# Scan exponents of a state-space layer: row-tiled matmuls, a select on GpSimd, and another order of the work

## The diff under test

The exponents D of a step come from four matmuls instead of ten. The contraction has 64 rows, at rows 0 to 63 for token chunks 0 and 1 and at rows 64 to 127 for chunks 2 and 3: six rows meet rows of ones, three more carry the other side, and 31 rows carry a staircase mask that covers what lies above the diagonal in blocks of four. The rows come from DRAM with eight small transfers for four steps. What the staircase leaves above the diagonal is set to zero after the exponential, by an `affine_select` of 128 x 1024 on GpSimd, which takes turns with the state product. VectorE's product M is moved from two per even step to one per step, one step before its use, and on TensorE the second exponent group of a pair is placed ahead of the z projection instead of behind it.

```diff
-    c.partT = al("partT", [96, 2 * 512], BF16)
-    c.partS = al("partS", [96, 2 * 512], BF16)
+    c.dl = al("dl", [128, 2 * 1024], BF16)
+    c.dr = al("dr", [128, 2 * 2048], BF16)
...
+def sp_a_parts(c, e, g):
+
+    m, hg, b = g // 4, g % 4, g % 2
+    if g >= 2:
+        e.wait_ge(c.a.D.sem, 4 * g - 4)
+    half = 128 * 384
+    for q in range(4):
+        rt, at = q // 2, b * 8 + q % 2 * 4
+        src = bass.AP(c.part_h.tensor, (2 * m + 1) * half + (q * 32 + 8 * hg) * 384,
+                      [[128, 6], [768, 4], [1, 128]])
+        e.dma_start(c.dl[64 * rt:64 * rt + 6, at * 128:(at + 4) * 128].rearrange(
+            "p (k t) -> p k t", k=4), src).then_inc(c.s["ad%d" % b], 16)
+        src = bass.AP(c.part_h.tensor, 2 * m * half + (q * 32 + 8 * hg) * 384,
+                      [[128, 3], [384, 8], [1, 128]])
+        e.dma_start(c.dr[64 * rt + 6:64 * rt + 9, at * 256:(at + 4) * 256].rearrange(
+            "p (h t) -> p h t", h=8), src).then_inc(c.s["ad%d" % b], 16)
 
 
...
+def pool_a_select(c, e, n, zero):
+
+    e.wait_ge(c.a.E.sem, n + 1)
+    M = v3(c.M[:, (n % 3) * 1024:(n % 3 + 1) * 1024], 8)
+    c.a.mk.up(e.affine_select(M, M, pattern=[[0, 8], [1, 128]], compare_op=ALU.is_ge, fill=zero, base=0,
+                              channel_multiplier=-1))
+
+
+def pool_a_tmp(c, e, i):
+
+    m, hg, q = i // 16, i // 4 % 4, i % 4
+    if i % 16 == 0:
+        e.wait_ge(c.s["at"], 16 * (m + 1))
+    if i >= 1:
+        e.wait_ge(c.a.S.sem, i)
+    c.a.tmp.up(e.tensor_mul(
+        v3(c.tmpS[:, (i % 2) * 512:(i % 2 + 1) * 512], 8, 64),
+        v3(c.Sst[:, hg * 512:(hg + 1) * 512], 8, 64),
+        colrep(c.tab, (m % 2) * 384 + 256 + q * 32 + hg * 8, 8)))
+
+
 def pool_a(c, e):
 
     s = c.s
     c.a.zero.up(e.memset(c.Sst, 0.0))
     c.a.zero.up(e.memset(c.Sstb, 0.0))
+    c.a.zero.up(e.memset(c.dl, 0.0))
+    c.a.zero.up(e.memset(c.dr, 0.0))
+    e.wait_ge(c.a.zero.sem, 4)
+    ones, low, neg = c.c_ones, c.c_mask01, c.c_maskb
+    for rt in range(2):
+        p0 = 64 * rt
+        e.dma_start(c.dl[p0 + 6:p0 + 9, :].rearrange("p (k t) -> p k t", t=128),
+                    bass.AP(ones.tensor, ones.offset, [[128, 3], [0, 16], [1, 128]])).then_inc(s["ac"], 16)
+        for hh in range(2):
+            e.dma_start(c.dr[p0 + 3 * hh:p0 + 3 * hh + 3, :].rearrange(
+                "p (k h t) -> p k h t", h=2, t=128)[:, :, hh, :],
+                bass.AP(ones.tensor, ones.offset, [[128, 3], [0, 16], [1, 128]])).then_inc(s["ac"], 16)
+        e.dma_start(c.dl[p0 + 32:p0 + 63, 0:128],
+                    bass.AP(low.tensor, low.offset + 4 * 128, [[4 * 128, 31], [1, 128]])).then_inc(s["am"], 16)
+        e.dma_start(c.dr[p0 + 32:p0 + 63, 0:128],
+                    bass.AP(neg.tensor, neg.offset + 4 * 128, [[4 * 128, 31], [1, 128]])).then_inc(s["am"], 16)
+    e.wait_ge(s["am"], 4 * 16)
+    for rt in range(2):
+        p0 = 64 * rt
+        for tile, n in ((c.dl, 16), (c.dr, 32)):
+            first = tile[p0 + 32:p0 + 64, 0:128]
+            c.a.zero.up(e.tensor_copy(v3(tile[p0 + 32:p0 + 64, 128:n * 128], n - 1), rep_mid(first, n - 1)))
...
-    e.wait_ge(c.a.zero.sem, 2)
-    for i in range(NB):
-        m, hg, q = i // 16, i // 4 % 4, i % 4
-        if i % 16 == 0:
-            e.wait_ge(s["at"], 112 * (m + 1))
-        if i >= 1:
-            e.wait_ge(c.a.S.sem, i)
-        if i >= 8 and i % 2 == 0 and (i - 8) // 2 < len(later):
-            sem, dst, src = later[(i - 8) // 2]
-            e.dma_start(dst, src).then_inc(s[sem], 16)
-        c.a.tmp.up(e.tensor_mul(
-            v3(c.tmpS[:, (i % 2) * 512:(i % 2 + 1) * 512], 8, 64),
-            v3(c.Sst[:, hg * 512:(hg + 1) * 512], 8, 64),
-            colrep(c.tab, (m % 2) * 384 + 256 + q * 32 + hg * 8, 8)))
+    e.wait_ge(c.a.zero.sem, 8)
+    zero = e.to_reg(0.0)
+    for b in range(-16, NB, 2):
+        for j in range(2):
+            if 0 <= b + 2 + j < NB:
+                pool_a_select(c, e, b + 2 + j, zero)
+            i = b + 6 + j
+            if 0 <= i < NB:
+                if i >= 8 and i % 2 == 0 and (i - 8) // 2 < len(later):
+                    sem, dst, src = later[(i - 8) // 2]
+                    e.dma_start(dst, src).then_inc(s[sem], 16)
+                pool_a_tmp(c, e, i)
...
 def pe_a_D(c, e, n):
 
-
-    m, c2 = n // 16, n % 16
-    bb = (m % 2) * 512
-    e.wait_ge(c.s["at"], 112 * (m + 1))
+    c2, g = n % 16, n // 4
+    if n == 0:
+        e.wait_ge(c.s["ac"], 6 * 16)
+        e.wait_ge(c.a.zero.sem, 8)
+    if n % 4 == 0:
+        e.wait_ge(c.s["ad%d" % (g % 2)], 128 * (g // 2 + 1))
     if n >= 1:
         e.wait_ge(c.a.E.sem, n)
-    two = bass.AP(c.sel.tensor, c.sel.offset + 2 * c2, [list(c.sel.ap[0]), [1, 2], [0, 128]])
-    for i in range(2):
-        bank = c.pb["CD"][:, i * 512:(i + 1) * 512]
-        e.matmul(v3(bank, 4), c.idb, rep_mid(c.maskb, 4), start=True, stop=False,
-                 skip_group_check=True)
-        for j in range(2):
-            q = 2 * i + j
-            e.matmul(bank[:, j * 256:(j + 1) * 256], c.partS[:, bb + q * 128:bb + (q + 1) * 128],
-                     two, start=False, stop=False, skip_group_check=True)
-        for hh in range(2):
-            out = bass.AP(bank.tensor, bank.offset + hh * 128,
-                          [list(bank.ap[0]), [256, 2], [1, 128]])
-            ins = e.matmul(out, fbc(c.sel[:, 2 * c2 + hh:2 * c2 + hh + 1]),
-                           c.partT[:, bb + i * 256:bb + (i + 1) * 256].rearrange(
-                               "p (q t) -> p q t", q=2),
-                           start=False, stop=(hh == 1), skip_group_check=True)
+    for q in (0, 2, 1, 3):
+        rt, at = q // 2, (g % 2) * 8 + (q % 2) * 4 + c2 % 4
+        ins = e.matmul(c.pb["CD"][:, q * 256:(q + 1) * 256],
+                       c.dl[64 * rt:64 * rt + 64, at * 128:(at + 1) * 128],
+                       c.dr[64 * rt:64 * rt + 64, at * 256:(at + 1) * 256],
+                       start=True, stop=True, tile_position=(64 * rt, 0))
     c.a.D.up(ins)
 
 
...
+        if even and 0 <= b + 3 < NB:
+            pe_a_D(c, e, b + 3)
         if n < NB:
             pe_a_ip(c, e, "z", n)
         if 0 <= i < NB:
@@ -928,8 +976,6 @@
             pe_a_xT(c, e, n - 1)
         if c2 == 3 and n < NB:
             pe_a_BT(c, e, n // 16)
-        if even and 0 <= b + 3 < NB:
-            pe_a_D(c, e, b + 3)
         if c2 == 5 and n < NB:
             pe_a_G(c, e, n // 16)
         if c2 == 15 and m >= 0:
...
 def dve_a_M(c, e, n):
     m = n // 16
-    e.wait_ge(c.a.E.sem, n + 1)
+    e.wait_ge(c.a.mk.sem, n + 1)
     e.wait_ge(c.a.Gm.sem, m + 1)
     M = v3(c.M[:, (n % 3) * 1024:(n % 3 + 1) * 1024], 2, 512)
     c.a.M.up(e.tensor_mul(M, M, rep_mid(c.Gm[:, (m % 2) * 512:(m % 2 + 1) * 512], 2, 512)))
@@ -1103,8 +1149,8 @@
                 e.wait_ge(c.a.sb.sem, i)
             c.a.S.up(e.tensor_add(c.Sst[:, hg * 512:(hg + 1) * 512],
                                   c.tmpS[:, (i % 2) * 512:(i % 2 + 1) * 512], pb["K"][:, 0:512]))
-        if b % 2 == 0 and 0 <= b + 2 < NB:
-            dve_a_M(c, e, b + 2)
+        if b >= -1 and b + 1 < NB:
+            dve_a_M(c, e, b + 1)
...
                                    colrep(c.tab, (mi % 2) * 384 + q * 32 + hg * 8, 8)))
-        if b % 2 == 0 and 0 <= b + 3 < NB:
-            dve_a_M(c, e, b + 3)
         if 0 <= n - 1 < NB:
```

More of the change, by code:

```diff
@@ L135, in build_core_program @@
     c.tab_h = dint("tab_h", [NMEGA, 128, 384], F32)
-    c.part_h = dint("part_h", [NMEGA, 128, 768], BF16)
+    c.part_h = dint("part_h", [NMEGA, 2, 128, 384], BF16)
     c.wqkb_h = dint("wqkb_h", [16, 128, DM], BF16)
@@ L151, in build_core_program @@
     c.idb = al("idb", [128, 128], BF16)
-    c.mask01b = al("mask01b", [128, 128], BF16)
-    c.maskb = al("maskb", [128, 128], BF16)
     c.onesrb = al("onesrb", [1, 128], BF16)
@@ L201, in build_core_program @@
     stW.close()
-    release(c, ("z0", "a"), ("c0", "g0", "wdt", "tab0", "tab1", "part0", "part1", "an", "at", "ar0", "ar1", "as0",
+    release(c, ("z0", "a"), ("c0", "g0", "wdt", "tab0", "tab1", "part0", "part1", "an", "at", "ad0", "ad1", "ac", "am", "ar0", "ar1", "as0",
                              "as1", "st0", "st1", "wo0", "wo1")
@@ L224, in tiles_w @@
     c.woutb = al("woutb", [128, 16 * 1024], BF16)
-    c.sel = al("sel", [96, 32], BF16)
 def tiles_0(c, st):
@@ L281, in sp_0 @@
             e.wait_ge(c.z0.part.sem, 6 * g + 6)
-            e.dma_start(c.part_h[g], c.parts[:, (g % 2) * 768:(g % 2 + 1) * 768]).then_inc(s["part%d" % (g % 2)], 16)
+            e.dma_start(c.part_h[g].rearrange("a p t -> p a t"),
+                        c.parts[:, (g % 2) * 768:(g % 2 + 1) * 768].rearrange("p (a t) -> p a t", a=2)
+                        ).then_inc(s["part%d" % (g % 2)], 16)
             e.wait_ge(c.z0.tab.sem, g + 1)
@@ L292, in pool_0 @@
     s = c.s
-    for dst, src in [(c.idb, c.c_id), (c.mask01b, c.c_mask01), (c.sel, c.c_sel), (c.maskb, c.c_maskb),
-                     (c.onesrb, c.c_ones[0:1, :])]:
```

(19 more changed lines are left out.)

## What the kernel has to compute

```python
z, xBC, dt = jnp.split(zxbcdt, [D_INNER, D_INNER + CONV_DIM], axis=-1)
...
xBC = jax.nn.silu(y_conv)                      # causal convolution of 4 taps
...
dt = jax.nn.softplus(dt + dt_bias)
A = -jnp.exp(A_log)
def scan_fn(state, inp):
    dt_t, x_t, B_t, C_t = inp
    decay = jnp.exp(A[None, :] * dt_t)
    state = state * decay[:, :, None, None]
    state = state + (x_t * dt_t[:, :, None])[..., None] * B_t[:, None, None, :]
    y_t = jnp.einsum('bhpn,bn->bhp', state, C_t)
    return (state, y_t)
...
y = y + x_part * jnp.repeat(D, HEADDIM)[None, None, :]
g = y * jax.nn.silu(z)
g = g * jax.lax.rsqrt(jnp.mean(g ** 2, axis=-1, keepdims=True) + EPS) * norm_w
return jnp.einsum('bld,df->blf', g, out_proj_w)
```

## Baseline

| what | us |
|---|---|
| times of 3 runs | 3985.0, 3991.17 (median), 4234.69 |
| the profiled execution's own time | 3982.96 |
| its span (slowest core, 5) | 3981.4 |
| PE, DVE, ACT, POOL busy in the span | 3382.6, 2426.5, 2161.3, 532.6 |
| stretch 820 to 936 us of the scan: PE, DVE, ACT, POOL busy of 116 | 105.72, 91.69, 77.50, 18.88 |
| the same stretch: the three-tap convolution of VectorE (`acc`, x42) | 36.4, mean 867 ns |
| one M of VectorE at 839.41 us, with nothing of GpSimd beside it | 0.68 |
| the same stretch: DVE idle before M until ACT's exponential; ACT idle before the exponential until PE | 7.9; 4.9 |

### Its profile

How to read it: one execution, slowest core, us unless ns; L and a number is a source line. 1 busy time by engine, 2 the same in 40 slices (tenths; PEclk the granted TensorE clock), 3 DMA queues, 4 the chain that set the end, 5 groups by cost and what they waited for, 6 DMA issues and landing times.

```text
span 3981.4 us, 72079 instructions; the slowest of 8 cores (3961.7 to 3981.4 us)
## 1 busy us (share of the span) xinstructions
PE 3382.6 (85%) x21034; PEld 1465.4 (37%) x21034; DVE 2426.5 (61%) x3777; ACT 2161.3 (54%) x2743; POOL 532.6 (13%) x888
## 2 busy tenths in 40 slices
PE   3367989989989976767788989999999999999987
PEld 2223444444444542322233333333333333333333
DVE  5578686686776844666766666554555554534554
ACT  3346575575665721012243646668677677778831
POOL 0001121111111111022121211111110111000010
PEclk9589999999999998989999999999999999999989
DMA  5486334343433315545555555544544544554444
GB/s 141 149 279 195 106 91 122 112 103 105 113 108 105 81 46 168 182 153 162 172 175 175 176 185 147 191 137 164 180 169 172 187 153 166 186 186 148 169 160 169
DMA packets 214895, 606.08 MB, mean 152 GB/s; under 512 B 32128, under 2 KB 55808, under 8 KB 199552
## 3 DMA queue, kind: packets, MB, share of 16 engines
q1 hardware_dynamic: 167408, 441.67, 33.6%
q0 software_dynamic: 28688, 84.31, 7.5%
q10 hardware_dynamic: 18432, 75.51, 6.1%
HBM read 514.24 MB, written 119.01 MB: 159 GB/s over the span
## 4 chain that ended last, share of the span: by engine, by line
PE 39%; DVE 9%; issue 6%; DMA 4%; ACT 3%; DVEq 0%; POOL 0%; ACTq 0%; SPq 0%; POOLq 0%
PE pA L1757 6%; PE pT L1687 5%; PE pB L1763 5%; PE pT L1683 4%; PE pT L1670 4%; PE pEF L1732 4%; PE pT L1693 3%; PE pT L1700 3%; PE pCD L1732 2%; PE pT L1677 2%; DVE den L2016 1%; DVE xrF L1964 1%; ACT pt L1848 1%; DVE t L1929 1%; DVE ogF L1989 1%
## 5 line engine op out<-in xcount | busy, mean ns | idle before, releaser
L1848 ACT ACTIVATE pt<-pEF,ebias 128x1024 bf16<-128x1024 f32 x576 | 615.2, 1068 | 656.5 <-PE pEF L1732 510.1
L1848 ACT ACTIVATE pt<-pCD,ebias 128x1024 bf16<-128x1024 f32 (+1 forms) x576 | 584.5, 1015 | 0.0
L1757 PE MATMUL pA<-pt,vb 128*64 128x512 bf16 (+3 forms) x2304 | 434.6, 375 | 30.3 <-POOL pt L1581 24.3
L1763 PE MATMUL pB<-pt,ones 128*64 128x512 bf16 (+3 forms) x2304 | 418.2, 364 | 0.0
L1042 DVE SCALAR_TENSOR_TENSOR acc<-xs,convw_sb,acc 128x512 f32<-128x512 bf16 x384 | 326.4, 850 | 38.0 <-ACT acc L955 7.3
L1683 PE MATMUL pT<-xkF,wsm 128*128 128x512 bf16 x1024 | 266.6, 404 | 62.9 <-DVE xrF L1964 32.6
L761 PE MATMUL pB<-xnb,winm 128*128 128x512 bf16 x1088 | 261.5, 384 | 46.4 <-ACT sz L1004 38.7
L1670 PE MATMUL pT<-xn,wsm 128*128 128x512 bf16 x1024 | 261.3, 384 | 40.7 <-DVE t L1929 34.5
L761 PE MATMUL pA<-xnb,winm 128*128 128x512 bf16 x1088 | 265.7, 388 | 30.2 <-DMA xnb<-xn_h 19.6
L1693 PE MATMUL pT<-wbg,kactF 128*128 128x512 bf16 x1024 | 253.1, 385 | 42.5 <-DVE ogF L1989 32.3
L1687 PE MATMUL pT<-wbg,xrF 128*128 128x512 bf16 x1024 | 250.8, 382 | 19.0 <-ACT xn2F L1800 14.2
(11 more groups left out here) (184 smaller groups left out, 5750.3 us busy)
## 6 DMA issues: line engine op xcount, KB each, us to landing
winm<-winb_h SPq DMA_DIRECT2D x238, 256.0 KB, 2.8
xa<-x SPq DMA_DIRECT2D x96, 512.0 KB, 7.8
xb<-x SPq DMA_DIRECT2D x96, 512.0 KB, 8.2
wsm<-wkb_h SPq DMA_DIRECT2D x128, 256.0 KB, 6.8
wbg<-wrb_h SPq DMA_DIRECT2D x32, 1024.0 KB, 6.7
wbg<-wfb_h SPq DMA_DIRECT2D x32, 1024.0 KB, 5.4
x<-xb POOLq DMA_DIRECT2D x64, 512.0 KB, 3.2
wsm<-wqkb_h SPq DMA_DIRECT2D x128, 256.0 KB, 2.9
```

The lines of the kernel that those rows point to most:

```text
L1757: e.matmul(c.pb["A"][64 * half:64 * half + 64, off:512], c.vb[:, slot + kt * 128 + 64 * half:slot + kt * 128 + 64 * half + 64], c.pt[:, pt ...
L1763: ins = e.matmul(c.pb["B"][64 * half:64 * half + 64, off:512], c.ones64, c.pt[:, pt + half * 512:pt + half * 512 + 512 - off], start=(kt = ...
L1848: c.f.exp.up(e.activation(out, banks, AF.Exp, bias=c.ebias[:, 1:2], scale=0.125))
```

## Measured

Slower: a run takes 3.0% more time than it did.

The kernel became slower. The ratio of its time to that of the kernel before is 1.0305, with a 95% interval of 1.0275 to 1.0335; it took 4106.7 to 4114.0 us, where the kernel before took 3985.0 and 3991.2. There it took 4098.2 us, against 3971.5 on core 0 of the kernel before.

The account below looks back on a forecast made before the run. VectorE was to bound the pair at 13.3 to 13.7 us plus idle, about 14.2 against 14.9: 0.7 us less, 64 times, 45 us, most of TensorE's gain ending as idle time. Forecast 3945 us, range 3870 to 4010.

Parts of the forecast that it names:

- The gain of the matmuls: TensorE in the scan: exponent group from 1.33 to about 0.25 us, 2.2 us less per pair, at most 140 us.
- The cost of the select: GpSimd's two selects per pair, 1.3 to 1.8 us each, cost VectorE 0.8 to 1.2 us more per pair.
- The place of the second group: TensorE's second exponent group ahead of z removes the wait of VectorE's M for the exponential, 1.1 us less per pair.
- The other side: Each select blocks VectorE throughout, 2.6 us per pair against 1.1 won back: about 4085 us; slower by over 2%, chance 0.13.

## Looking back

### Why the prediction was wrong

The forecast was 3945 us, 45 us faster; the kernel came out 3.05% slower, 4107 to 4114 us where 3985 to 3991 stood.

**The main cause.** Two parts of the change each lengthen a pair of steps by about 2 us, beside each other: GpSimd's select holds up VectorE's convolution, and the exponent group ahead of z delays z and with it ScalarE. Both act on a loop of ScalarE and VectorE: exponential, copies of the x projection, convolution on VectorE, SiLU on ScalarE, and round again.

| row-tiled exponents, M one step before its use, and | time, us | core 0, us |
|---|---|---|
| select, second group ahead of z (the change) | 4106.7 to 4114.0 | 4098.2 |
| no select, second group ahead of z | 4070.9 | 4065.4 |
| select, second group behind z | 4068.9 | 4056.3 |
| neither | 3951.1 | 3938.3 |
| select of 8 columns, second group behind z | 3980.3 (0.9992 of before) | 3971.9 |

The select alone costs 118 us, the place of the exponent group alone 120, and both together 159 (4110 less 3951). They do not add up, as they delay the same SiLU of the loop, that of the even step: it starts 5.4 us after the pair's first exponential with neither, 7.5 with the select alone, 7.7 in most pairs with the group ahead of z alone, and 7.5 to 7.7 with both. The later one sets it, and so each pair takes the longer of two times: with the select most pairs take 16.5 us whatever the clock, with the group ahead of z and no select 14.5 to 17.1 by the clock, and with both none inside a group of tokens takes less than 16.5. So taking out either one gives back only 40 us. (The kernels without the select leave up to three entries above the diagonal in each block of four unmasked: they tell where the time went, and cannot stand in for the changed one.)

**The gain of the matmuls: right in size, and right that most of it ends as idle time.** I put an exponent group at 0.25 us after 1.33; it takes 0.33. That is 1.0 us of TensorE per step, 128 us in all. With the matmuls alone in place, without the select and with both orders as before, the kernel took 3937.3 us, about 50 us less than before. Most of the 1.0 us is the smaller number of columns: the ten matmuls had 3072 and the four have 1024, which at the old rate (1.33 us for 3072) would take 0.44 us, an estimate. The Trainium skill, TensorEngine Tiling (Array Packing), "Theoretical Speedup", gives up to 2x for a contraction of at most 64 rows. The trace has less: 0.33 us instead of that 0.44, 1.3x.

**The cost of the select: right that GpSimd holds VectorE up, wrong in size and in path.** This is the first of the two steps that failed. I had VectorE pay 0.8 to 1.2 us more per pair, by the mean excess of M in the kernel before, and let its busy time bound the pair at about 14.2 us. But GpSimd's two selects and the state product now run almost without a gap behind the pair's two exponentials, and there the convolution of the even step stands. In most pairs its three taps take 4.8 to 4.9 us instead of 2.45, one of them 3.15 instead of 0.75, so 2.4 us per pair, on the loop. The select itself was shorter than my estimate of 1.3 to 1.8 us (1.13 in the mean). VectorE's busy time did not bound the pair either: in the four pairs from 873.27 to 940.46 us it was busy 14.3 of 16.8 us (12.5 of 14.6 before). I spread the cost over VectorE's busy time, and should have asked which VectorE instruction would meet GpSimd, and who waits for it: before, a single state product met the convolution, and its longest tap was 1.64 us (1.95 for B and C).

**The place of the second group: wrong sign.** This is the other step that failed. I booked it as a gain of 1.1 us per pair, since VectorE's M waited for the exponential. M no longer waits, but that comes from M's own new place: it waits as little with the group back behind z, and with M in its old place it waits 54 us in 460 to 1420 us (48 before). Nor was the wait won back, as it went to the convolution (68 us idle before it until ScalarE in the same stretch, 5 before). And I missed that the group has a wait of its own, for the pair's first exponential to leave the one buffer `CD`, with z behind it in an in-order queue. That wait is 139 us in 460 to 1420 us (38 before). Behind it z runs at a granted clock of 0.50 in many pairs, 3.4 to 3.6 us instead of 1.9, and ScalarE's next table load comes 2.0 us later. This alone was 120 us.

Most of it comes through the lower clock. With the group ahead of z and no select, two pairs that follow each other had the same wait of 3.71 us: with z at a granted clock of 1.00 the pair took 14.56 us, with z at 0.55 in the mean it took 15.98. Seven pairs of that scan kept the full clock (14.5 to 14.8 us); with neither part a pair takes 14.1. So the wait by itself is worth about 0.5 us, and the lower clock behind it another 1.4 and, in many pairs, more (16.9 to 17.1 us). No run held the clock fixed; this is read from pairs of one run.

**The other side.** The slower case that I named had each select block VectorE for its whole length, a pair of 16.4 us and 4085 us in all. The measured pair is 16.8 and the time 4110. Its number is near by luck in part. It was the nearer story of the select, with a chance of 0.13 (with the select and the group behind z a pair took 16.5 us and the kernel 4068.9), but its 1.1 us won back was not there, and it had nothing of the wait and the lower clock ahead of z.

### What to carry to other kernels

When work moves to GpSimd, ask which VectorE instruction will run at that moment, and count the whole run of back-to-back GpSimd instructions against it. Before an instruction is moved forward in an in-order queue, look up what it waits for itself: everything behind it inherits that wait. And where undoing one suspect gives back a third of the loss, undo two at once before judging: costs on parallel branches of one loop don't add up.

### What was not expected of the hardware

- A VectorE instruction that reads two SBUF tiles did not get in between two GpSimd instructions that followed each other: one tap took 3.15 us (0.75 alone) across a state product of 1.05 and a select of 1.09 us. In the kernel before no tap was longer than 1.95 us.
- The hold-up goes both ways. The select of 128 x 8 bf16 took 0.19 us in 49 of 96 cases and 0.6 to 0.7 in most of the others, which stood beside the convolution. Its mean of 0.39 is therefore not its own length. With 0.41 us for 256 columns (the median in attention) and 1.09 for 1024, a select costs about 0.2 us and 0.9 ns per column, an estimate from these three.
- The wait ahead of a group does not by itself tell what clock the group will get. After 2.5 us of waiting (888.9 to 891.4 us of the changed kernel) the clock stayed at 1.00, after 3.7 us (904.2 to 907.9) it was 0.50 for the next 4 us. In the kernel without a select it fell after 2.9 us of waiting (0.61 in the 2 us after 881.8, then 0.50), and of two waits of 3.71 us one left it at 1.00 and the other did not.
- It was the waits that slowed TensorE, and not the shorter queue: z's matmuls took 477 ns in the changed kernel and 386 before, but 388, at a granted clock of 0.98, where the row-tiled exponents stood alone and 1 us per step had gone from TensorE as well.
